# Where a graph and mixture-of-experts kernel normalises its nodes, clears its accumulator and splits its weights

## What was changed

- The 24 weights are no longer split in the prologue but during the six leading batches: halves are loaded, ScalarE rounds them to the high part, VectorE (before: GpSimd) subtracts, SyncE stores the low part. All this shares one queue with the loads of the batches, and the first expert's low parts are loaded after it.
- ScalarE clears the accumulator (before: GpSimd).
- x is loaded straight into the tile that becomes the table's chunk, four chunks at a time, and ScalarE normalises it in place from `rstd` and `shift` (before: VectorE, out of place). TensorE turns two blocks into one bank, and ScalarE copies both in one instruction.
- VectorE computes the statistics of the chunks between the pieces of the edges' work; the scores are split into three parts once, for all 49 blocks, behind the last chunk.
- The fallback branch moves into the prologue's block, so one barrier fewer lies between prologue and main block; the first steps and rows of the batches are loaded ahead of the barrier.

```diff
...
+            XB = 4
+            xnq = sb(pa, "xnq", [P, XB, LC, ROW], F32)
+            xnq_t = sb(pa, "xnq_t", [P, 1, ROW], F32)
...
+            PAIRS = [(c, i, min(2, CHUNK[c] - i)) for c in range(CH) for i in range(0, CHUNK[c], 2)]
+            last_pair = [max(u for u, p in enumerate(PAIRS) if p[0] == c) for c in range(CH)]
+
+            def chunk_of(c):
+                return xnq_t[:] if CHUNK[c] == 1 else xnq[:, c % XB]
...
+                load_x(2)
+                load_x(3)
+                load_x(CH - 1)
...
+                for c in range(XB, CH - 1):
+                    load_x(c)
                 sp.wait_ge(rows_out, 48)
-                for n in range(WS):
-                    sp.wait_ge(wl_out[n], 16 * (3 * NE // WS))
+                for k in range(2):
+                    sp.dma_start(hot_t[:, k % 2, :], rows_ap[k, :].partition_broadcast(P)).then_inc(bc_in[k % 2], 16)
+                for k in range(RING):
+                    sp.dma_start(step[:, k % RING, :], step_ap[:, k * SW:(k + 1) * SW]).then_inc(step_in[k % RING], 16)
...
-                nc.gpsimd.memset(acc[:], 0.0).then_inc(pool_a, 1)
-
-                for n in range(3 * NE):
-                    pool.wait_ge(hi_done, n + 1)
-                    after(pool, wl_out[n % WS], 16 * (n // WS))
-                    nc.gpsimd.tensor_tensor(out=wls[:, n % WS, :], in0=raw[n % RB], in1=wh[:, n, :].bitcast(F32),
-                                            op=ALU.subtract).then_inc(lo_done, 1)
...
+                for c in range(CH):
+                    pool.wait_ge(q_copied, 2 * (c + 1))
+                    pool.dma_start(table_ap[c * LC * P:(c * LC + CHUNK[c]) * P, :].rearrange("(b p) r -> p b r", p=P),
+                                   chunk_of(c)).then_inc(table_out[c], 16)
+                for c in range(CH):
+                    pool.wait_ge(table_out[c], 16)
...
             @block.scalar
             def _(act):
+                A = nc.scalar.activation
+                act.wait_ge(plain, 1)
+                A(acc[:], ones[:, 0:1].broadcast_to([P, NB * MW]), ACT.Copy, scale=0.0).then_inc(zeroed, 1)
...
+                def turned(u):
+                    c, i, n = PAIRS[u]
+                    act.wait_ge(xt_done, u + 1)
+                    after(act, q_done, u - 1)
+                    nc.scalar.copy(xt[:, u % 2, 0:n * KC * P], bank[5 + u % 2][:, 0:n * KC * P]).then_inc(xt_copied, 1)
+
+                def scores(c):
+                    nb = CHUNK[c]
+                    act.wait_ge(q_done, last_pair[c] + 1)
+                    q = bank[7][:, 256:256 + nb * Q].rearrange("p (b q) -> p b q", q=Q)
+                    nc.scalar.mul(chunk_of(c)[:, 0:nb, D:ROW], q, 0.25).then_inc(q_copied, 1)
+                    nc.scalar.mul(q_keep[:, c * LC:c * LC + nb, :], q, 0.25).then_inc(q_copied, 1)
+
+                deviations(0)
+                for u, (c, i, n) in enumerate(PAIRS):
+                    if i == 0:
+                        act.wait_ge(rs_ready, c + 1)
+                    for j in range(i, i + n):
+                        last = A(chunk_of(c)[:, j, 0:D], chunk_of(c)[:, j, 0:D], ACT.Identity, bias=shift[:, c, j:j + 1], scale=rstd[:, c, j:j + 1])
+                    last.then_inc(xn_ready, 1)
+                    if i == 4:
+                        deviations(c + 1)
+                    if u >= 1:
+                        turned(u - 1)
+                    if i == 2 and c >= 1:
+                        scores(c - 1)
+                    if i == 4 and c == 0:
+                        act.wait_ge(bn_var, 1)
+                        A(bn_d[:], bn_v[:], ACT.Sqrt).then_inc(bn_sd, 1)
+                scores(CH - 2)
+                turned(len(PAIRS) - 1)
+                scores(CH - 1)
...
+                def turn(u):
+                    c, i, n = PAIRS[u]
+                    pe.wait_ge(xn_ready, u + 1)
+                    after(pe, xt_copied, u - 1)
+                    for j in range(n):
+                        for k in range(KC):
+                            mm = nc.tensor.transpose(bank[5 + u % 2][:, (j * KC + k) * P:(j * KC + k + 1) * P],
+                                                     chunk_of(c)[:, i + j, k * P:(k + 1) * P], ident[:])
+                    mm.then_inc(xt_done, 1)
+
+                def score(u):
+                    c, i, n = PAIRS[u]
+                    pe.wait_ge(xt_copied, u + 1)
+                    if i == 0:
+                        after(pe, q_copied, 2 * c)
+                    for j in range(n):
+                        for k in range(KC):
+                            mm = nc.tensor.matmul(bank[7][:, 256 + (i + j) * Q:256 + (i + j + 1) * Q],
+                                                  xt[:, u % 2, (j * KC + k) * P:(j * KC + k + 1) * P], wd_t[:, k, :],
+                                                  start=(k == 0), stop=(k == KC - 1))
+                    mm.then_inc(q_done, 1)
+
                 pe.wait_ge(bn_var, 1)
-                for c in range(TC):
-                    for h in range(H):
-                        mm = nc.tensor.transpose(bank[6 + c // 2][:, (c % 2 * H + h) * P:(c % 2 * H + h + 1) * P],
-                                                 dclamp[:, h, c * P:(c + 1) * P], ident[:])
-                    mm.then_inc(rowt_done, 1)
-
-                def body(c, nb, par_):
-                    pe.wait_ge(xn_ready, c + 1)
-                    for j in range(nb + 1):
-                        if j < nb:
-                            if j >= 2:
-                                pe.wait_ge(xt_copied, c * LC + j - 1)
-                            for k in range(KC):
-                                mm = nc.tensor.transpose(bank[j % 2][:, k * P:(k + 1) * P], xnq[:, par_, j, k * P:(k + 1) * P], ident[:])
-                            mm.then_inc(xt_done, 1)
-                        if j >= 1:
-                            pe.wait_ge(xt_copied, c * LC + j)
-                            for k in range(KC):
-                                mm = nc.tensor.matmul(bank[2][:, (j - 1) * Q:j * Q], xt[:, (j - 1) % 2, k * P:(k + 1) * P], wd_t[:, k, :],
-                                                      start=(k == 0), stop=(k == KC - 1))
-                            mm.then_inc(q_done, 1)
-
-                chunks(pe, body)
+                for u in range(len(PAIRS) + 1):
+                    if u < len(PAIRS):
+                        turn(u)
+                    if u >= 1:
+                        score(u - 1)
+                    if u == LC // 2:
+                        pe.wait_ge(evac, 1)
+                        for c in range(TC):
+                            for h in range(H):
+                                mm = nc.tensor.transpose(bank[c // 2][:, (c % 2 * H + h) * P:(c % 2 * H + h + 1) * P],
+                                                         dclamp[:, h, c * P:(c + 1) * P], ident[:])
+                            mm.then_inc(rowt_done, 1)
...
+                statistics(0)
+
+                dve.wait_ge(part_done, 1)
+                V.tensor_copy(par[:].rearrange("p a b -> p (a b)"), bank[7][:, 0:160])
+                link(V.tensor_copy(wd_t[:].rearrange("p k q -> p (k q)"), bank[7][:, 160:160 + KC * Q]))
+                pv = par[:].rearrange("p (l n) m -> p l n m", l=2)
+                V.tensor_scalar(bn_v[:], pv[:, :, 4, :], BN_EPS, None, ALU.add).then_inc(bn_var, 1)
...
+                inverse(0)
+                statistics(1)
...
+                inverse(1)
+                statistics(2)
+                inverse(2)
                 for c in range(0, TC, 2):
                     dve.wait_ge(rowt_done, c + 2)
-                    V.tensor_copy(rows_sb[:, c:c + 2, :], bank[6 + c // 2][:].rearrange("p (c e) -> p c e", e=TE)).then_inc(rowt_copied, 1)
-                base = done[0]
-                dve.wait_ge(lo_done, 3 * NE)
-                with dve.Fori(0, CH // 2 - 1) as it:
-                    here[0], here[1] = it * (2 * per) + base, 0
-                    norm(it * 2 + 1, LC, 1)
-                    split_q(it * 2, LC, 0)
-                    norm(it * 2 + 2, LC, 0)
-                    split_q(it * 2 + 1, LC, 1)
-                base += 2 * per * (CH // 2 - 1)
-                here[0], here[1] = base, 0
-                V.memset(x_tile[:, 0, 0, :], 0.0).then_inc(tail_cleared, 1)
-                norm(CH - 1, LC, 1)
-                split_q(CH - 2, LC, 0)
-                norm(CH, 1, 0)
-                split_q(CH - 1, LC, 1)
-                split_q(CH, 1, 0)
-                base += here[1]
+                    V.tensor_copy(rows_sb[:, c:c + 2, :], bank[c // 2][:].rearrange("p (c e) -> p c e", e=TE)).then_inc(rowt_copied, 1)
+                statistics(3)
+                inverse(3)
+                statistics(CH - 3)
+                inverse(CH - 3)
+                statistics(CH - 2)
+                inverse(CH - 2)
+                statistics(CH - 1)
+                inverse(CH - 1)
...
+                dve.wait_ge(q_copied, 2 * CH)
```

(160 more changed lines are left out.)

237 lines of the change are left out of this document (39 added, 198 removed).

## The program it belongs to

```python
def _L0_gnn_ref(Xe, src, dst, W_dis):            # Xe: layernorm(x), 6250 nodes x 256, float32
    q = Xe @ W_dis.T * 0.25                      # 16 scores a node
    E = jnp.sum(q[src] * q[dst], axis=-1)        # 100000 edges, sorted by dst
    aij, rij = relu(E), relu(-E)
    A_sum, R_sum = segment_sum(aij, dst), segment_sum(rij, dst)
    XeA_sum = segment_sum(Xe[src] * aij[:, None], dst)
    return (XeA_sum + Xe * R_sum[:, None]) / (A_sum + R_sum + 0.01)[:, None]

def _L0_ffn_ref(x, ...):                         # 8 experts of 256 x 256, three layers
    w = softmax(mean(x, axis=0) @ Wr + br)       # the mean is over a batch of one
    h = relu(_bn(einsum('bfd,edh->bfeh', x, W1) + b1, ...))
    h = relu(_bn(einsum('bfeh,ehk->bfek', h, W2) + b2, ...))
    y = einsum('bfeh,ehd->bfed', h, Wo) + bo
    return einsum('bfed,fe->bfd', y, w)

x = x + _L0_gnn_ref(layernorm(x), src, dst, W_dis)
x = x + _L0_ffn_ref(layernorm(x)[None], ...)[0]
```

## Baseline

| | before |
|---|---|
| median of the timed runs | 1564.51 us |
| the profiled execution, its own time | 1566.6 us |
| its span in the profile | 1564.8 us |
| TensorE busy | 1403.7 us (90%) |
| VectorE busy | 1201.5 us (77%) |
| ScalarE busy | 1061.9 us (68%) |
| GpSimd busy | 922.7 us (59%) |
| chain that ended last, by engine | TensorE 64%, VectorE 10%, ScalarE 7%, issue 6%, GpSimd 3% |
| granted TensorE clock, mean | 0.948 of full speed |

### Its profile

How to read it: one execution, slowest core, us unless ns; L and a number is a source line. 1 busy time by engine, 2 the same in 40 slices (tenths; PEclk the granted TensorE clock), 3 DMA queues, 4 the chain that set the end, 5 groups by cost and what they waited for, 6 DMA issues and landing times.

```text
span 1564.8 us, 29664 instructions
## 1 busy us (share of the span) xinstructions
PE 1403.7 (90%) x8986; PEld 1300.2 (83%) x8986; DVE 1201.5 (77%) x3231; ACT 1061.9 (68%) x2176; POOL 922.7 (59%) x941
## 2 busy tenths in 40 slices
PE   1492568999999999999999999999999999999997
PEld 1382447889989898989999998989898999898896
DVE  7872367788888888888888888888888887665654
ACT  2330346778787787777787777777787777676675
POOL 7402777777777777777777777777777771000000
PEclk9555689999999999999999999999999999999999
DMA  5854556677767677766667677767676674443443
GB/s 187 283 182 147 132 163 207 205 226 223 228 208 237 211 226 225 222 218 213 216 212 236 200 229 226 220 207 238 201 228 213 202 246 122 132 135 111 132 122 111
DMA packets 172657, 308.32 MB, mean 197 GB/s; under 512 B 40698, under 2 KB 73270, under 8 KB 172502
## 3 DMA queue, kind: packets, MB, share of 16 engines
q1 hardware_dynamic: 128582, 176.99, 35.5%
q0 software_dynamic: 43920, 129.43, 28.1%
HBM read 285.68 MB, written 20.64 MB: 196 GB/s over the span
## 4 chain that ended last, share of the span: by engine, by line
PE 64%; DVE 10%; ACT 7%; issue 6%; POOL 3%; DMA 1%; DVEq 0%; SPq 0%; ACTq 0%; POOLq 0%
PE bank L820 17%; PE bank L825 9%; PE bank L827 9%; PE bank L826 9%; PE bank L869 5%; PE bank L870 5%; PE bank L871 5%; POOL rows L794 3%; ACT rows L972 2%; ACT h_f L989 2%; DVE acc L1217 2%; PE bank L889 1%; PE bank L810 1%; DVE e_sc L1098 1%; DVE acc L1121 1%
## 5 line engine op out<-in xcount | busy, mean ns | idle before, releaser
L794 POOL DMA_INDIRECT rows<-xn_table,step x880 | 868.7, 987 | 292.1 <-issue 269.2
L972 ACT ACTIVATE rows<-rows 128x256 f32<-128x256 f32 x880 | 396.0, 500 | 181.5 <-DVE rows L1100 181.5
L820 PE MATMUL bank<-rows,hot 128*128 128x258 f32 x1760 | 468.8, 391 | 17.7 <-issue 17.4
L989 ACT ACTIVATE h_f<-bank,bn_c,bn_s 128x384 f32<-128x384 f32 (+1 forms) x544 | 352.7, 648 | 160.9 <-PE bank L827 156.8
L820 PEld LDWEIGHTS bank<-rows,hot 128*128 128x128 f32 x1760 | 329.3, 194 | 58.1 <-issue 27.6
L869 PE MATMUL bank<-wh,h_hi 128*128 128x256 f32 x784 | 245.1, 313 | 20.2 <-issue 15.8
L1195 DVE TENSOR_TENSOR h_lo<-h_f,h_hi 128x384 fp32r<-128x384 f32 (+1 forms) x272 | 148.0, 545 | 119.9 <-ACT h_hi L996 99.0
L870 PE MATMUL bank<-wh,h_lo 128*128 128x256 f32 x784 | 220.8, 282 | 0.0
L871 PE MATMUL bank<-wl,h_hi 128*128 128x256 f32 x784 | 218.7, 279 | 0.0
L1121 DVE TENSOR_TENSOR acc<-acc,bank 128x258 f32 x440 | 183.8, 418 | 43.7 <-PE bank L820 40.9
L1200 DVE TENSOR_TENSOR h_lo<-h_f,h_hi 128x384 fp32r<-128x384 f32 (+1 forms) x272 | 146.1, 538 | 74.3 <-ACT h_hi L1002 73.9
(11 more groups left out here) (164 smaller groups left out, 1952.2 us busy)
## 6 DMA issues: line engine op xcount, KB each, us to landing
wl<-wl_rows SPq DMA_DIRECT2D x408, 256.0 KB, 3.7
hot_t<-dst_rows SPq DMA_DIRECT2D x110, 256.0 KB, 5.0
rows<-xn_table,step POOLq DMA_INDIRECT x880
xn_table<-xnq POOLq DMA_DIRECT2D x6, 1088.0 KB, 5.8
x_tile<-in_x SPq DMA_DIRECT2D x6, 1024.0 KB, 8.5
wl_rows<-wls SPq DMA_DIRECT2D x24, 256.0 KB, 3.9
xt_f<-xn_table SPq DMA_DIRECT2D x15, 384.0 KB
xg<-in_x SPq DMA_DIRECT2D x15, 384.0 KB
```

What stands on the lines that cost most here:

```text
L794: pool.indirect_dma_start(out=rows[:, r, s, :], out_offset=None, in_=table_ap, in_offset=bass.IndirectOffsetOnAxis(ap=step[:, r, s:s + 1], ...
L820: mm = M(prod[s % 2][:, 0:MW], hot[:, s, h, :], rows[:, k % RING, s * H + h, 0:MW], start=(h == 0), stop=(h == H - 1))
L972: A(rows[:, r, s, 0:D], rows[:, r, s, 0:D], ACT.Copy, scale=rows[:, r, s, D:D + 1]).then_inc(msg_ready, 1)
L989: A(h_f[:, m, 0:T], zed[m][:, 0:T], ACT.Relu, bias=bn_c[:, layer, 2 * e + m:2 * e + m + 1], scale=bn_s[:, layer, 2 * e + m:2 * e + m + 1]) ...
```

## A guess before measuring

Work before the first expert's start was taken to bound the end, as TensorE has no room afterwards. 1564.5 - 39 (earlier first gather) + 9 (weights in leading batches) + 6 (wait at their end) = 1540.5 us; predicted 1540 us, 1524 to 1557 us.

## Timing with the edit

The kernel now needs 1.6% less time.

The changed kernel took 1539.01 us (median; 1532.66 to 1541.28 over four runs), the kernel before 1563.98 us beside it: a ratio of 0.9835, 95% interval 0.9812 to 0.9859.

What follows compares the result with a forecast made beforehand.

Steps and rivals of the forecast that it cites:

- TensorE has no room from the first layer on: Main block: between 240 and 1240 us TensorE waits 15.9 us in its largest group, so an earlier start shortens the end.
- First gather near 105 us, 39 us earlier: End of the prologue: first gather moves from 144.28 us to near 105 us, 39 us off the time.
- The norms were to start at 33 us: Prologue: the table's first chunk, normalised from 52.58 us before, is normalised from near 33 us.
- The table was to take 59 us: Table stage: bound by TensorE at half clock, 49 blocks take 59 us, done near 92 us.
- A block was put at 1.2 us: Table stage: 88 to 94 matmuls in 20 us are read as 1.2 to 1.35 us a block.
- The clearing slows the edges, 6 us: Prologue: edges' first conversion took 7.70 us while GpSimd cleared the accumulator; clearing on ScalarE gives back 6 us.
- Weights in the leading batches, 9 us for lack of DMA capacity: Six leading batches: 12.6 MB of weights share DMA engines with gathers, about 1.5 us too much a batch, 9 us lost.
- Its 5.3 us for the gathers of a batch: Leading batches: per batch of 10 us, 5.3 us of gather transfers stand beside 6.2 us of further transfers.
- 6 us at the end of the leading batches: Behind the last leading batch: last weight's store and first expert's loads make TensorE wait 6 us.
- The way to the other side: Leading batches: ScalarE, VectorE and DMA queue hand half weights on in turn, 10 to 17 us each; 1573.5 us; slower 0.05.

## Review

### Why the prediction was right, and where a step missed

**Main cause.** The kernel became 25.0 us faster (1563.98 to 1539.01 us) because the first gather, which needs the whole table, starts at 105.0 us instead of 144.3 us, while splitting the weights during the leading batches (the six batches ahead of the first expert layer) takes part of it back. With the weights left out of the leading batches the kernel took 1524.3 us, 39.6 us less than the kernel before beside it; with them 1539.0 us. So 39.3 us came from the shorter prologue and 14.7 us were given back. The prologue got shorter in three places: 26.0 us before the first normalisation, 7.4 us in the table stage and 5.9 us between the table and the first gather.

**What bounds the end.** The prediction said that TensorE has no room from the first layer on and that whatever brings this start forward comes off the end. That missed a part. The first layer started 18.4 us earlier and the end 28.0 us. In the kernel before the gathers were only just ahead: VectorE waited 12.1 us for gathered rows in the 101 us behind the first layer. In the changed kernel GpSimd gathered on while the leading batches were slow (76 gathers issued at the first layer, not 66), and the wait was 1.3 us. A delay of the leading batches is partly paid back by the lead that it gives the gathers. The other kernels fall in line:

| kernel | gathers issued when the first layer begins | VectorE's waits for gathered rows in the next 101 us | first layer to end |
|---|---|---|---|
| weights left out of the leading batches | 65 | 11.0 us | 1337.4 us |
| before | 66 | 12.1 us | 1337.5 us |
| row load moved ahead of the weights | 71 | 5.6 us | 1332.6 us |
| most weight bytes left out | 74 | 0.9 us | 1327.5 us |
| changed | 76 | 1.3 us | 1327.9 us |
| clearing back on GpSimd | 78 | 0.5 us | 1327.3 us |

TensorE's clock does not explain it: its granted mean over the 101 us was 0.98 before and 0.97 in the changed kernel. The lead alone was not varied by an experiment.

**First gather near 105 us, 39 us earlier.** Measured 105.01 us and 39.3 us, but by errors that cancel. The norms were to start at 33 us and did at 26.6. The table was to take 59 us and took 68.5 up to its last store, since the second chunk waits for the edges' tail in VectorE's order (ScalarE idle 6.00 us before 38.45 us) and TensorE turns the edges' rows in between. From there the prediction had 13 us left to the first gather, and it was 9.9. A block was put at 1.2 us, the low end of what was read as 1.2 to 1.35; six matmul records belong to a block, so the 94 and 88 in 20 us of the kernel before are 1.28 and 1.36 us. It measured 1.23 us, with TensorE busy for 20.00 of 20 us at a granted clock of 0.50 and ScalarE for 13.7. In the kernel before, part of the table stage was GpSimd's doing: VectorE normalised the first eight blocks in 10.71 us beside GpSimd's weight subtractions, and each later chunk of eight in 2.67 us.

**The clearing slows the edges, 6 us.** Right: with the clearing put back on GpSimd alone the conversion took 7.75 us instead of 0.69, the first gather came 6.8 us later and the kernel took 1547.5 us. The Trainium skill, SBUF — State Buffer, section "SBUF: two separate sides", says that the pair of ports which VectorE and GpSimd have in common is locked by the one that starts first for its whole instruction, when VectorE copies, casts or scales in a mode that uses both ports; the trace agrees, as the conversion ends 0.6 us after the 10.62 us clearing. The rest of the 26.0 us before the first normalisation is read from the traces and was not tested: the edges' first part, up to the count of pairs, came to its last operation 13.1 us earlier (14.55 against 27.64 us), and the first norms no longer stand behind the edges' last part. Of the 13.1 us 7.1 are the clearing (21.65 us with it back on GpSimd); the other 6.0 are six VectorE operations that stood beside GpSimd's weight subtractions, such as one of 1.74 us that takes 0.69 us now, while two reductions took 1.2 us either way.

**Weights in the leading batches, 9 us for lack of DMA capacity.** The failed step. (Its 5.3 us for the gathers of a batch is 0.52 of 10 us, which is 5.2; the nine become 8.4.) The DMA engines were busy for 0.85 and 0.88 between 160 and 200 us, full in bursts of 4 us (1.02 to 1.06) but not throughout. What stretched the batches was the one SyncE queue: each batch's row load stood behind its weight loads and stores, which wait for VectorE, and VectorE then waited for the rows, 19.5 us over five batches (1.6 us before). With the row load moved ahead of the weights, same bytes, that wait vanished, the first layer came 11.8 us earlier and the kernel took 1528.2 us. Bytes matter through the landing: with most of them left out, the order of the changed kernel kept, a row load landed in 3.8 us and not 5.2, 10.8 us of waits stayed, and the kernel took 1529.0 us. Only with the row load ahead were the engines full over 40 us, at 0.99 and 1.01.

**6 us at the end of the leading batches.** Missed too. From the cast of the first layer's inputs to its first matmul it took 3.7 us, against 2.7 before; 0.58 us of that was a wait for the low part (2.77 us with the row load moved ahead, when the engines were full). The loads ran beside the softmax of the gates.

**The sum.** Given back at the first layer, by the two terms of 9 and 6 us: 15 us forecast, 20.9 measured. Won back by the gathers: none forecast, 9.6 measured in the profiled execution, where the net is 11.3. Against the kernel without weights the net is 14.7 us in the medians. The forecast of 1540 us met the 1539.0 us, since the credit of 9.6 us that it left out made up for a charge that it had 5.9 us too small, and the medians lie 25.0 us apart where the profiled executions lie 28.0: that the total came out within 1.0 us is luck. That the earlier first gather outweighs what the weights give back is not luck: the run without the weights shows both parts.

**Why not slower.** The way to the other side was a hand-to-hand chain that stretches each batch from 10 to 17 us. The chain exists, but cost 3.3 us a batch (cast of the inputs 100.2 us after the first gather instead of 80.4, over six batches).

### What to carry to other kernels

When work moves into a stage that a producer paces (here GpSimd's gathers), ask what else shares the queue that issues its loads: a load that the next batch needs must not stand behind transfers that wait for this batch's arithmetic. Price a start that comes earlier at the producer, and a stretch of the consumer's stage separately: part of the stretch is returned if the producer runs on meanwhile. A long memory clear on GpSimd is not free while VectorE works on the critical path; a ScalarE with nothing else to do took 10.74 us for it against GpSimd's 10.62.

### What the runs showed of the hardware

- GpSimd's clearing stopped one VectorE conversion nearly until its end: 7.75 us instead of 0.69 us, with nothing else changed. The next VectorE instruction, of the same 128x1024 shape and with GpSimd idle, took 0.67 us.
- TensorE's granted clock is shown as 1.00 until 33 us, but the matmuls don't bear that out for the first of them. Two matmuls of the same form took 0.57 us at 23.05 us and 0.37 us at 27.88 us, with 1.00 shown at both:

```profile
23.05 0.57 PE L371 MATMUL bank<-sels,t_fs 128*128 128x440 f32 x1
...
27.88 0.37 PE L371 MATMUL bank<-sels,t_fs 128*128 128x440 f32 x1
```

- The granted clock was 0.50 (1.2 GHz of 2.4) from 40 to 80 us with TensorE shown busy throughout by transposes and 16-column matmuls. It had fallen by 34 us, when TensorE had just gone idle, for 6.0 us. Four transposes took 0.66 us at 30.35 us and 1.06 us at 43.81 us. In the leading batches the clock went back and forth between the two levels (0.59 to 0.74 in windows of 20 us from 120 to 200 us), and it was 1.00 from 220 to 240 us, with the experts' layers running. The Trainium skill, TensorE: Matmul & The Clock Gate, Part 1, has the half clock as the default that activity lifts. The slow first matmuls agree; from 40 to 80 us the half clock stayed although TensorE shows no idle time.
- DMA engines at 0.99 to 1.01 of their time moved 334 GB/s of gathers of 1,088-byte rows and weights together, and GpSimd kept issuing gathers at its pace (15.43 and 15.12 us busy of 20, against 15.13 with the engines at 0.60).
